# Moving the FFN's stationary operand tiles ahead of its weights in the on-chip buffer

**Trace summary.** One profiled execution on the slowest core, in us unless ns is written; L12 is line 12 of the kernel. 1 busy time (PEld: TensorE's weight loads), 2 busy tenths in 40 slices (PEclk: granted clock), 3 DMA queues, 4 the chain that ended last, 5 costly groups with the idle time before them and its releaser, 6 DMA issues.

```text
span 1322.4 us, 20410 instructions
## 1 busy us (share of the span) xinstructions
PE 1242.7 (94%) x6004; PEld 966.1 (73%) x6005; DVE 703.3 (53%) x1921; ACT 438.6 (33%) x785; POOL 232.2 (18%) x286
## 2 busy tenths in 40 slices
PE   4999988999999999999999997899999999999994
PEld 3554454787878887888888876688788888887883
DVE  6778864556453364245323525584554455447552
ACT  3233314244343243224322323322432333235331
POOL 2000010006013103300331023027411111110111
PEclk9999999999999999999999999899999999999998
DMA  9600000164344425342444154028752355337422
GB/s 352 241 1 1 0 33 0 52 214 121 132 147 105 120 80 140 100 127 104 108 107 140 48 189 112 26 49 267 213 143 52 64 141 139 53 64 238 128 48 32
DMA packets 72212, 146.63 MB, mean 111 GB/s; under 512 B 11826, under 2 KB 12560, under 8 KB 72148
## 3 DMA queue, kind: packets, MB, share of 16 engines
q1 hardware_dynamic: 54468, 99.41, 22.3%
q0 software_dynamic: 17680, 46.43, 16.3%
HBM read 87.15 MB, written 58.67 MB: 110 GB/s over the span
## 4 chain that ended last, share of the span: by engine, by line
PE 58%; DMA 5%; DVE 5%; issue 4%; POOL 3%; ACT 1%; DVEq 0%; SPq 0%; POOLq 0%; ACTq 0%
PE B L1992 20%; PE B L1844 16%; PE B L1851 8%; PE B L1775 6%; PE B L1928 3%; PE B L1875 2%; DMA arow<-counts,idxA 2%; DMA xg<-slots 2%; POOL chosen_ids L608 1%; PE B L1973 1%; POOL slots L716 1%; DMA out_rows<-y,y_tok 1%; PE B L2034 1%; PE B L1613 1%; PE B L1868 1%
## 5 line engine op out<-in xcount | busy, mean ns | idle before, releaser
L1992 PE MATMUL B<-GUWH,xtH 128*128 (+1 forms) x344 | 144.5, 420 | 0.8 <-DVE xtL L1431 0.8
L1992 PE MATMUL B<-GUWL,xtH 128*128 (+1 forms) x344 | 136.0, 395 | 0.0
L1992 PE MATMUL B<-GUWH,xtL 128*128 (+1 forms) x344 | 135.9, 395 | 0.0
L723 POOL DMA_INDIRECT out_rows<-y,y_tok x44 | 68.8, 1564 | 366.4 <-ACT y L967 356.6
L1120 DVE TENSOR_SCALAR key<-iota_key,keyT,neg_win 128x320 bf16<-128x320 int16 x240 | 88.2, 368 | 0.0
L1775 PE MATMUL B<-GH,conv 128*128 128x512 f32 x210 | 82.2, 392 | 2.9 <-ACT conv L850 2.9
L1775 PE MATMUL B<-GL,conv 128*128 128x512 f32 x210 | 81.9, 390 | 0.0
L844 ACT ACTIVATE hsXH<-XT 128x512 fp32r<-128x512 f32 x40 | 25.3, 631 | 163.2 <-PE B L1844 161.2
L1992 PE MATMUL B<-DNWH,htH 128*128 x176 | 75.3, 428 | 1.7 <-DVE htL L1431 1.7
L1992 PEld LDWEIGHTS B<-GUWH,xtL 128*128 128x128 f32 x344 | 64.7, 188 | 15.7
L1992 PEld LDWEIGHTS B<-GUWH,xtH 128*128 128x128 f32 x344 | 64.8, 188 | 12.5 <-DVE xtL L1431 0.9
(11 more groups left out here) (374 smaller groups left out, 2787.4 us busy)
## 6 DMA issues: line engine op xcount, KB each, us to landing
raw<-in_L_ffn_expert_gate_up SPq DMA_DIRECT2D x16, 1024.0 KB, 5.3
slots<-fill SPq DMA_DIRECT2D x5, 2112.0 KB, 19.7
hidden<-tr SPq DMA_DIRECT2D x40, 256.0 KB, 2.0
xg<-slots SPq DMA_DIRECT2D x34, 264.0 KB, 2.7
raw<-in_L_ffn_expert_down SPq DMA_DIRECT2D x8, 1024.0 KB, 5.7
counts<-astage SPq DMA_DIRECT2D x10, 648.0 KB, 3.1
W1R<-in_L_gnn_Wr SPq DMA_DIRECT2D x4, 1024.0 KB, 6.1
W1R<-in_L_gnn_Wl SPq DMA_DIRECT2D x4, 1024.0 KB, 8.4
```

Source lines behind the costliest of these rows:

```text
L723: pool.indirect_dma_start(out=out, out_offset=bass.IndirectOffsetOnAxis(ap=y_tok[:, 0:1], axis=0), in_=y[:, :], in_offset=None, compute_op ...
L1992: last = pe.matmul(bank, rows[a][:, k, :], weights[b](k), start=k == 0 and n == 0, stop=k == KD - 1 and n == 2)
```

**Old kernel.**

| quantity | value |
|---|---|
| time, median of 3 runs | 1326.71 us (1326.36 to 1327.46) |
| profiled execution, its span | 1322.4 us |
| PE busy | 1242.7 us (94%) |
| PE weight load busy | 966.1 us (73%) |
| DVE busy | 703.3 us (53%) |
| ACT busy | 438.6 us (33%) |
| granted TensorE clock | 9 tenths or more in all but two of 40 slices |
| chain that ended last | PE 58%, DMA 5%, DVE 5%; L1992 20%, L1844 16%, L1851 8% |

**Reference program.**

```python
def _swiglu(combined):
    gate, up = jnp.split(combined, 2, axis=-1)
    return jax.nn.silu(gate) * up

xn = _layernorm(x, axis=-1)
x = x + gnn(xn, ...) + mix(xn[None], ...)[0]
# the FFN, on xf = _layernorm(x): [1250, 512]
shared_out = _swiglu(xf @ shared_gate_up.T) @ shared_down.T
affinity = jax.nn.sigmoid(xf @ gate_w.T)
_, sel = jax.lax.top_k(affinity + expert_bias, 3)
sel_aff = jnp.take_along_axis(affinity, sel, axis=1)
gating = sel_aff / (sel_aff.sum(axis=-1, keepdims=True) + 1e-09)
hidden = _swiglu(jnp.einsum('td,efd->tef', xf, expert_gate_up))      # 16 experts
expert_out = jnp.einsum('tef,edf->ted', hidden, expert_down)
sel_out = jnp.take_along_axis(expert_out, sel[:, :, None], axis=1)
out = x + shared_out + jnp.einsum('tk,tkd->td', gating, sel_out)
```

**Modification.** The two tensors `xt` (H and L) and the two `ht` are placed ahead of `GUW`, where they stood between `xg` and `sig`. Each takes 2,048 bytes of a partition, so `GUW`, `DNW`, `raw` and `xg` move up by 8,192 bytes, and everything from `sig` on stays where it was. `xg` takes 528 x 4 = 2,112 bytes. No instruction, semaphore or transfer is changed but for its addresses.

```diff
--- before.py
+++ after.py
@@ -223,12 +223,12 @@
 
 
     place[0] = X0 + NT * D * 4
+    xt = [here(f"xt{s}", [P, KD, P], F32R) for s in "HL"]
+    ht = [here(f"ht{s}", [P, KD, P], F32R) for s in "HL"]
     GUW = [here(f"GUW{s}", [P, 2, KD, GU], F32R) for s in "HL"]
     DNW = [here(f"DNW{s}", [P, 2, KD, D], F32R) for s in "HL"]
     raw = here("raw", [P, WB, D], F32)
     xg = here("xg", [P, ROW], F32)
-    xt = [here(f"xt{s}", [P, KD, P], F32R) for s in "HL"]
-    ht = [here(f"ht{s}", [P, KD, P], F32R) for s in "HL"]
     sig = here("sig", [P, FF], F32)
     ug = here("ug", [P, FF], F32)
     hid = here("hid", [P, FF], F32)
```

**Forecast.** TensorE was taken to bound the FFN: 1,560 products at 6.5 ns each gave 10.1 us. With 1.9 us doubtful, and parts with late row transfers, 9 us was taken: 1317.7 us, range 1315.5 to 1323.

**Effect.** Run time stayed within half a per cent, down by 0.36%.

The changed kernel takes 1323.12 us (1319.37 to 1326.99, median of 22 runs) beside 1327.25 us for the kernel before (1321.58 to 1335.43, 22 runs). The ratio of the two is 0.9964, 95% interval 0.9953 to 0.9975: by it 4.8 us less, between 3.3 and 6.2 (the two medians alone differ by 4.1). It is faster, by about half of the 9 us that were forecast. The forecast range, 1315.5 to 1323 us, counted from a time before of 1326.71 us; 0.9964 of that is 1321.9 us, inside the range, while the median itself lies 0.1 us above it. Either way the result is at the range's upper end.

What follows compares the result with a forecast made beforehand.

Steps and rivals of the forecast that it cites:

- The cause, that the stationary tiles lay off the 256-byte grid: In the FFN, xt and ht lie 64 bytes off the grid behind the 2,112-byte row buffer, which slows TensorE's products.
- That TensorE sets the pace in the routed tiles: In the FFN from 850 us on, TensorE bounds the time: 99.03 of 100 us busy, products laid end to end.
- The signs the cause was read from: Product records: 394 ns median with xtL, 389 with conv and aconv on the grid, 393 with WOL 64 bytes off.
- The size of a product's gain: Each of 1,560 FFN products goes from 233.5 to 227 ns, 6.5 ns each, 10.1 us in all.
- The doubt about the tiles that convert weights: Eight FFN tiles interleave transposes and may wait for VectorE instead, so 1.9 us of the gain is doubtful.
- The waits that would grow: In the FFN, possible waits for VectorE in eight converting tiles, 1.9 us doubtful, and parts where late row transfers end the wait.
- The rival that had the time at 1330 us: The slower pace belongs to the weights' region or traffic beside them; the new place adds as much again; slower 0.05.

**Why the prediction had the direction and the cause right and the size too large.**

**The cause, that the stationary tiles lay off the 256-byte grid: right, and shown.** The forecast was that the FFN's row tiles `xt` and `ht` cost TensorE time because the 2,112-byte row buffer in front of them left them 64 bytes off, and that the new order helps only by bringing them onto it. With the old order kept and 192 spare bytes in front of `xt`, the kernel ran at 0.9966 of before (0.9948 to 0.9984) and its products to the nanosecond at the changed kernel's pace. With the new order and 64 bytes of offset it ran at 1.0001 (0.9988 to 1.0015). A plain FFN tile of 36 products takes 9.28 us with the tiles off the grid and 9.13 us with them on it. That is the main cause of the measured gain of 4.8 us (3.3 to 6.2). With the weights 64 bytes off instead, a tile took 9.15 us, so neither the weights nor the distance between the two operands is the cause.

**That TensorE sets the pace in the routed tiles: right.** There the chain of waits is products end to end, and the 32 tiles behind the first eleven went from 338.9 to 334.8 us in one pair of profiles and from 338.7 to 334.4 in the other.

**The signs the cause was read from: weaker than they looked.** One was the record of an attention product, 393 ns with `WOL` 64 bytes off. But there `WOL` is the moving operand and `QH`, on the grid, the stationary one. The other was the median record of 394 ns with `xtL` against 389 in the graph stage. The kernel before has products with both operands on the grid that show 393 ns as well, behind a group of transposes, and their string of twelve takes 2.75 us in the chain, 229 ns each, in front of the very string of 20 that gave the 227 ns:

```profile
L1851 PE MATMUL B<-W2H,agtL x84: 388/393/397, 399.1 to 810.1; 128*128 128x512 f32 x84
```

```profile
507.09 0.44 PE B L1915 x4
507.53 2.75 PE B L1851 x12
510.28 4.54 PE B L1775 x20
```

So a part of the difference was there for another reason, and these rows would have shown it. The offset itself was worked out from the allocator's sums, and that it costs what a tile gained here is shown by the runs and not by these rows.

**The size of a product's gain: this is the term that failed.** The forecast gave all 1,560 products the whole difference between the graph stage's 227 ns and the FFN's 233.5 ns, 6.5 ns each, 10.1 us in all. (The 5.61 us of the string of 24 that it named are 233.8 ns each; 233.5 is the mean of the steps of 231 and 236 ns in the trace.) Measured: 24 gate and up products went from 5.687 to 5.555 us, 5.5 ns each, and 12 down products from 2.886 to 2.862, 2.0 ns each. Together that is 0.156 us a tile, not 36 x 6.5 ns = 0.234, and 43 x 0.156 = 6.7 us where 10.1 were summed. The 227 ns had been read from a string of 20 products with no transposes in front of it. In the FFN each string starts behind four transposes, and after those the steps wander between 224 and 236 ns for seven products and more, on the grid too. Two thirds of the gain forecast for the down products and a sixth of gate and up's went there. With the transposes before the down products taken out, these took 2.724 us, 12 x 227 ns. The graph stage's own products behind transposes show it as well: the 12 products with `W2` take 2.83 us from start to start, the first step 313 ns and the next six 224 to 236 ns.

**The doubt about the tiles that convert weights: right in one of the eight.** The forecast held back 1.9 us for eight of these, in case they wait for VectorE. Four of them went from 14.57 to 14.43 us, as much as a plain one, and three longer ones, of 15.2 to 15.4 us, lost 0.10 to 0.13 us. The eighth, the tenth tile of the FFN, does wait for VectorE's `GUWL`, 0.8 and 1.9 us in the two profiles of the kernel before and 1.9 and 1.7 in the two of the changed one, and gained nothing that can be seen: 15.5 and 16.6 us before, 16.5 and 16.3 after.

**The waits that would grow: not in the sum.** The forecast gave the first ten tiles their full share and named no waits that could grow but those of the eight tiles and of late row transfers. In the first eleven tiles TensorE's busy time fell from 114.3 and 114.5 us to 113.1 and 113.0, and its waits grew from 1.5 and 2.6 us to 3.6 and 3.1; the whole took 115.8 and 117.1 us before and 116.7 and 116.1 after. With ten of the thirty scatters left out these tiles took 114.6 us before and 113.6 after. In the 32 routed tiles the busy time fell by 4.8 us and the waits took back 0.7 and 0.4. Why VectorE's results come late in the first tiles is open, but for this: the wait in the tenth goes away with the ten scatters.

**The sum as it came out.** TensorE's busy time fell by 4.8 us in the 32 routed tiles and by 1.2 and 1.4 us in the first eleven, and the waits took back 2.8 us in one pair of profiles and 0.9 in the other. That leaves 3.2 and 5.3 us; 4.8 were measured. That the time lies at the end of the forecast range, and not far beyond it, is due to the range's width, since its upper end stood for a gain of 3.7 us, and not to the sum. The rival that had the time at 1330 us, with the slow pace belonging to the weights' region, fell: beside the weights and on the grid the tiles were quick, and beside them and off it slow.

**What to carry to other kernels.**

Put stationary operands of TensorE on multiples of 256 bytes of the partition (of the region that the kernel's own tensors count from) and look for odd row lengths in front of them: 192 spare bytes were worth 158 ns of a tile here, 1.7%. Read TensorE's pace from start to start of its products, not from its busy share and not from the length of their records. And before a pace seen in one stage is promised to another, compare what stands in front of the strings: a pace that holds for 20 products in a row need not be reached by 12 behind a group of transposes. And look at the waits after the change too: where another engine's work ends just ahead of TensorE's, a quicker product turns into a longer wait.

**What the runs showed of the hardware.**

- The start address of the stationary operand sets the pace of products of 128x128 by 512 columns of the kernel's fp32 type for products (F32R): 227 ns from start to start on the grid once a string has settled, 231 and 236 in turn 64 bytes off it. Offsets of 32 and 64 bytes cost 0.15 us in a tile of 36 products, 128 bytes 0.12. The load's own record shows none of it: its median is 188 ns in both kernels. Why an offset costs that was not tried.
- The Trainium skill, in "SBUF — State Buffer", section Operand start alignment, lets an operand start at any multiple of its element size, and says that this is about what is legal and not about speed. No run here speaks against the first; on speed, the runs show 9.28 us a tile at 32 and 64 bytes off the grid, both of them legal, and 9.13 us on it.
- The moving operand's offset is worth less: 64 bytes cost 0.04 us of 24 products and gave 0.01 us back over 12. Over the 32 routed tiles, some of which convert weights as well, it cost 1.4 to 1.8 us in one profile, where the stationary operand's offset cost 4.1 and 4.4.
- After four transposes of 128 columns the next products are 313 ns and then 224 to 236 ns apart until, after seven to ten steps, they settle at 227. Off the grid the first step is 320 ns, and the others stay at 231 and 236 in turn through a string of 24.
